# Order of the sines inside a half: two heads side by side, or one head after the other

## Chip, cores and metric

One core of a Trainium2 chip. The metric is the device time of the whole kernel in microseconds, as the median of several runs.

## What is computed

The input x has 16 batch elements of 512 tokens with 128 features. A small feed-forward block, an attention block and the feed-forward block again are added to x. The attention has 16 heads of 8 features, and its weights come from five sines in place of a softmax:

```python
sim = einsum('bhid,bhjd->bhij', q, k) / sqrt(8) / temp
for fi, freq in enumerate([31, 37, 41, 43, 47]):
    scores += alpha[:, fi] * sin(2*pi * sim / freq + phi[:, fi])
w = sigmoid(scores)
w = w / (w.sum(-1) + 1e-10)
out = layernorm(einsum('bhij,bhjd->bhid', w, v) @ Wo.T + bo)
x = x + out
```

## The kernel before

The batch elements follow one another (`row`, a loop over b). The 16 heads of one are worked on in two halves of 8 heads (`UNITS`). A *sine* here is the result for one head and one frequency: 512 x 512 numbers, as 128 partitions x 2048. A half has 40 of them, and the function `order` says which head and frequency stands at which of the 40 positions; PE, ScalarE and VectorE all read it.

- PE (`angle_set`, line 836) makes the angles of a sine in four matmuls of 128x512, one per bank of PSUM. Three banks form a *set*; there are two sets, used in turns, and 54 sets in a half (52 of three banks, two of two).
- ScalarE (`sines`, line 1306) takes the sine of one set in one instruction, so a sine instruction covers three quarters of a position. It writes into `sins`, a ring of 6 slots of 128x2048. Before the instruction in which position m begins, it waits until the slot of position m - 6 is free (`slot_freed`, line 1303).
- VectorE (`add_sines`, line 1731) adds the five sines of a head with four additions of 128x2048 into `acc`: sum = sum x ratio + sine. The first addition of a head takes two sines (positions with f = 0 and f = 1), so position f = 0 has none of its own. Between additions, at fixed positions, other work is written out (`first_half`, `second_half`): copies out of PSUM at position 3, at 13 in a second half, reciprocals at 10 and a product at 25 in a first half, the copy of the values at 22 or 20.
- After its 40 sines ScalarE takes the sigmoid of the 8 heads of the half (line 1335) and loads its function table before and after. VectorE meanwhile ends its additions and then does the layer norms (first half), or the next batch element's keys and queries (second half).
- PE multiplies the sigmoids with the values (`attend`, line 844). SP and POOL issue the loads of queries and keys, two heads at a time (`load_pair`).

The order before goes by pairs of heads: positions 0 to 3 of a pair are head 0 with frequencies 0 and 1, then head 1 with 0 and 1; from the third frequency on the two heads alternate. So an addition beyond a head's first one comes two additions after the one whose sum it takes, and it waits for that one:

```python
dve.wait_ge(b_sin, sine_ready(b, half, m) + SET_CREDIT)
...
    dve.wait_ge(b_fma, base + added(m) - 2)
    before = acc[:, unit, :]
```

At the start (`first_queries`, line 1520) VectorE writes the scaled queries of the first pair, one frequency at a time, before it begins with the additions.

Of the kernel before, what the change touches and what calls it, by code (L numbers as in the profile page):

```python
# [8 lines left out]
NF = len(FREQS)  # L9
# [8 lines left out]
UNITS = QPH * G  # L18
# [56 lines left out]
def build(nc, x, Wq, bq, Wk, bk, Wv, bv, Wo, bo, alpha, phi, temperature, gamma, beta,  # L75
# [4 lines left out]
    with ctx:  # L80
# [3 lines left out]
        def sem(name):  # L84
            return ctx.enter_context(nc.semaphore(name))
# [209 lines left out]
        b_fma = sem("b_sine_added")  # L295
# [118 lines left out]
        def order():  # L414


            head = [(0, 0), (0, 1), (1, 0), (1, 1)] + [(a, f) for f in range(2, NF) for a in range(2)]
            return [(2 * pair + a, f) for pair in range(UNITS // 2) for a, f in head]

        ADDS_HALF = UNITS * (NF - 1)  # L420
        ADDS_ROW = HALVES * ADDS_HALF
# [1 line left out]
        def added(m):  # L423


            return len([f for _, f in order()[:m + 1] if f > 0])

        def last_addition(unit):

            return added(max(m for m, (u, f) in enumerate(order()) if u == unit))  # L430

        def freed(m):

            return added(m + 1 if order()[m][1] == 0 else m)
# [13 lines left out]
        def sine_ready(b, half, m):  # L448

            return b * SETS_ROW + half * SETS_HALF + set_of(BLOCKS * m + BLOCKS - 1) + 1  # L450
# [932 lines left out]
        def _(dve):  # L1383
# [329 lines left out]
            def add_sines(b, half, beside):  # L1713


                base = b * ADDS_ROW + half * ADDS_HALF + SINE_CREDIT
                for m, (unit, f) in enumerate(order()):
                    q = half * QPH + unit // G
                    h = q * G + unit % G
                    beside(m)  # L1720
                    dve.wait_ge(b_sin, sine_ready(b, half, m) + SET_CREDIT)
                    if f == 0:
                        continue
                    if f == 1:

                        dve.wait_ge(b_pv, b * NQ + q - QPH + 1 + PV_CREDIT)
                        before = sins[:, (m - 1) % SINS, :]
                    else:
                        dve.wait_ge(b_fma, base + added(m) - 2)
                        before = acc[:, unit, :]  # L1730
                    ins = nc.vector.scalar_tensor_tensor(out=acc[:, unit, :], in0=before, scalar=ratio[:, h, f - 1:f],  # L1731
                                                         in1=sins[:, m % SINS, :], op0=ALU.mult, op1=ALU.add)
                    ins.then_inc(b_fma, 1)

            def row(b, first, further, more, last):
# [24 lines left out]
                def second_half(m):  # L1760
# [7 lines left out]
                    if m == 20 and not last:  # L1768
                        copy_values(b + 1, 0, BK_A)

                add_sines(b, 0, first_half)
                layer_norms(b, b, further, not first)
                if first:
                    split_keys(1)
                    split_queries(1)
                if further:
                    copy_x1_transposed(b)
                add_sines(b, 1, second_half)
                if further:
                    take_keys(b + FIRST, BK_A)  # L1780
# [108 lines left out]
```

## Time and profile before

| | |
|---|---|
| median of 3 runs | 2931.53 us (2930.41 to 2933.91) |
| profiled execution, its own time | 2930.05 us |
| its span (first to last instruction) | 2928.0 us |
| ScalarE busy | 2887.8 us, 99% |
| VectorE busy | 2731.4 us, 93% |
| PE busy (matmuls) | 2154.9 us, 74% |
| mean granted clock of TensorE | 0.941 |

The span is the time between the first and the last instruction of the profiled execution; its own time is a little longer, and it lies within the spread of the runs. Busy shares count an engine's instructions, not its waits.

### The profile page before, as it was taken

How to read it: one execution, taken by the hardware profiler on the slowest of the kernel's cores; microseconds unless marked ns; L12 is line 12 of the kernel's file. 1: busy time of each engine (PE TensorE's matmuls, PEld its weight loads, DVE VectorE, ACT ScalarE, POOL GpSimd, SP SyncE). 2: the span in 40 equal slices, each digit the busy share in tenths (PEclk: the TensorE clock that was granted, in tenths of full speed). 3: DMA queues.
4: the chain of work that ended last, by engine and by line, in shares of the span. 5: the costliest groups of instructions: out<-in, count | busy, mean ns of one | idle time of the engine just before them, and what ended most of it. 6: DMA issues, size and time to landing. Idle time of an engine off the chain costs nothing.

```text
span 2928.0 us, 31523 instructions
## 1 busy us (share of the span) xinstructions
PE 2154.9 (74%) x8679; PEld 1108.2 (38%) x8679; DVE 2731.4 (93%) x2374; ACT 2887.8 (99%) x2126; POOL 258.3 (9%) x373
## 2 busy tenths in 40 slices
PE   7677777768777777777687777777777777767677
PEld 5334333334333343333343333433334333334335
DVE  8899999999999999999999999999999999999787
ACT  7999999999999999999999999999999999999997
POOL 3010101001010100001000010010100101000000
PEclk9999998999999999999999999999999999999999
DMA  5475445564455654455644556544556445565331
GB/s 126 105 162 127 92 108 119 109 141 101 97 111 108 140 111 97 110 118 119 129 98 102 116 112 130 118 94 105 124 115 140 92 106 108 108 139 105 86 70 27
DMA packets 101620, 323.93 MB, mean 111 GB/s; under 512 B 37935, under 2 KB 40886, under 8 KB 79142
## 3 DMA queue, kind: packets, MB, share of 16 engines
q1 hardware_dynamic: 72438, 239.13, 33.2%
q0 software_dynamic: 28704, 84.04, 16.8%
q8 instruction: 23, 0.38, 0.1%
q10 hardware_dynamic: 432, 0.20, 0.0%
q14 instruction: 23, 0.19, 0.0%
HBM read 215.73 MB, written 101.84 MB: 108 GB/s over the span
## 4 chain that ended last, share of the span: by engine, by line
ACT 61%; issue 22%; DVE 10%; PE 4%; ACTq 1%; DMA 1%; SPq 1%; DVEq 0%; POOL 0%; POOLq 0%
ACT sins L1306 45%; ACT acc L1335 12%; DVE acc L1731 9%; PE ps L836 3%; ACT L1335 1%; ACT L1306 1%; ACTq L1304 1%; PE ps L736 0%; SPq L530 0%; PE ps L731 0%; DMA k_image<-k_sp 0%; ACT hc L1351 0%; ACT wa L1358 0%; PE ps L844 0%; DMA kt<-k_image 0%
## 5 line engine op out<-in xcount | busy, mean ns | idle before, releaser
L1306 ACT ACTIVATE sins<-ps 128x1536 f32<-128x1536 f32 (+1 forms) x1728 | 2304.6, 1521 | 7.3 <-PE ps L836 6.3
L836 PE MATMUL ps<-qt,kt 128*128 128x512 f32 x5120 | 1666.7, 435 | 554.5 <-ACT sins L1306 514.1
L1731 DVE SCALAR_TENSOR_TENSOR acc<-acc,ratio,sins 128x2048 f32<-128x2048 f32 x768 | 1749.5, 2344 | 1.2 <-ACT sins L1306 1.2
L836 PEld LDWEIGHTS ps<-qt,kt 128*128 128x128 f32 x5120 | 841.6, 190 | 1287.5 <-ACT sins L1306 1157.5
L1731 DVE SCALAR_TENSOR_TENSOR acc<-sins,ratio 128x2048 f32<-128x2048 f32 x256 | 594.0, 2340 | 120.7 <-ACT sins L1306 120.7
L1335 ACT ACTIVATE acc<-acc 128x2048 f32<-128x2048 f32 x255 | 465.4, 1900 | 0.4
L844 PE MATMUL ps<-acc,v_s 128*32 128x512 f32 x2296 | 314.9, 669 | 113.4 <-ACT acc L1335 111.4
L844 PEld LDWEIGHTS ps<-acc,v_s 128*32 128x32 f32 x2296 | 61.3, 121 | 330.1 <-ACT acc L1335 202.6
L1157 POOL DMA_DIRECT2D q_image<-q_hi x60 | 34.9, 581 | 1444.6 <-DMA kt<-k_image 1401.0
L742 PE MATMUL ps<-hTa,wqk 128*128 128x256 f32 x120 | 48.5, 520 | 95.6 <-DVE xk L1538 95.6
L1160 POOL DMA_DIRECT2D k_image<-k_sp x180 | 100.4, 565 | 3.9 <-issue 3.9
L1187 POOL TENSOR_TENSOR rs<-var,mhalf 128x8 f32<-128x8 f32 x16 | 26.6, 1663 | 609.4 <-DVE var L1414 609.4
L742 PEld LDWEIGHTS ps<-hTa,wqk 128*128 128x128 f32 x120 | 28.8, 254 | 107.7 <-DVE xk L1538 102.3
L1580 DVE SCALAR_TENSOR_TENSOR q_lo<-xq,s_f,q_hi 128x512 fp32r<-128x512 f32 x80 | 58.1, 745 | 0.2 <-DVEq L1585 0.2
L1115 POOL TENSOR_TENSOR rs_x<-var_x,mhalf 128x4 f32<-128x4 f32 x14 | 19.2, 1374 | 408.6 <-DVE var_x L1414 408.6
L748 PEld LDWEIGHTS ps<-wvT,hT 128*128 128x128 f32 x256 | 48.8, 190 | 11.5
L748 PE MATMUL ps<-wvT,hT 128*128 128x64 f32 x256 | 42.7, 248 | 0.0
L1335 ACT ACT_TABLE_LOAD x32 | 41.1, 1283 | 0.6
L1306 ACT ACT_TABLE_LOAD x32 | 41.1, 1283 | 0.6
L1408 DVE TENSOR_SCALAR wa<-xa,mv,rs 128x128 f32<-128x128 f32 x56 | 15.6, 343 | 25.0 <-POOL rs L1187 25.0
L1576 DVE TENSOR_SCALAR q_hi<-xq,s_f 128x512 fp32r<-128x512 f32 x75 | 34.8, 481 | 0.5
L1627 DVE COPY o_sb<-ps 128x512 f32<-128x512 f32 x32 | 21.9, 683 | 10.5 <-PE ps L844 10.5
(179 smaller groups left out, 751.6 us busy)
## 6 DMA issues: line engine op xcount, KB each, us to landing
qt<-q_image SPq DMA_DIRECT2D x504, 320.0 KB, 5.9
q_image<-q_hi POOLq DMA_DIRECT2D x60, 640.0 KB, 12.6
kt<-k_image SPq DMA_DIRECT2D x252, 128.0 KB, 6.7
k_image<-k_sp POOLq DMA_DIRECT2D x186, 128.0 KB, 15.8
q_image<-q_lo POOLq DMA_DIRECT2D x30, 640.0 KB, 12.7
xc<-x_scratch SPq DMA_DIRECT2D x16, 256.0 KB, 2.8
hT<-hTa SPq DMA_DIRECT2D x15, 256.0 KB, 2.4
oT_scratch<-o_sb SPq DMA_DIRECT2D x240, 16.0 KB
```

Of the source, the lines that this page charges most:

```text
L742: mm = nc.tensor.matmul(ps[:, bank, cols], weights[:, n, :], src[:, cols], start=True, stop=True)
L748: mm = nc.tensor.matmul(ps[:, bank, VH * t:VH * (t + 1)], hT[:, P * t:P * (t + 1)], wvT[:, VH * half:VH * (half + 1)], start=True, stop=True)
L836: mm = nc.tensor.matmul(ps[:, (s % SETS) * BANKS_SET + i, :], kt[:, slot, a, P * kb:P * (kb + 1)], qt[:, slot, f, :], start=True, stop=True)
L844: mm = nc.tensor.matmul(ps[R * g:R * (g + 1), BK_B, cols], v_flat[:, t, at:at + R], acc[:, q * G + g, L * t + cols.start:L * t + cols.stop ...
L1157: pool.dma_start(q_d[heads, HD * at:HD * (at + 1)].rearrange("h r f l -> h r (f l)"), src).then_inc(b_img[part], 16)
L1160: pool.dma_start(k_d[heads, c, HD * at:HD * (at + 1), :], k_sp[rows_p, n_k, :].bitcast(F32)).then_inc(b_img[part], 16)
L1304: act.wait_ge(b_t, n + 1)
L1306: act.activation(ring[:, at:at + hi - lo, :], ps[:, bank:bank + hi - lo, :], ACT.Sin, scale=-TWO_PI_DOWN).then_inc(b_sin, 1)
L1335: act.activation(acc[:, u, :], acc[:, u, :], ACT.Sigmoid, scale=scales[h]).then_inc(b_sig, 1)
L1576: nc.vector.tensor_scalar(q_hi[:, f, :], xq[:, :], s_f[:, f:f + 1], None, ALU.mult).then_inc(b_step, 1)
L1580: nc.vector.scalar_tensor_tensor(out=q_lo[:, f, :], in0=xq[:, :], scalar=s_f[:, f:f + 1], in1=q_hi[:, f, :].bitcast(F32), op0=ALU.mult, op ...
L1731: ins = nc.vector.scalar_tensor_tensor(out=acc[:, unit, :], in0=before, scalar=ratio[:, h, f - 1:f], in1=sins[:, m % SINS, :], op0=ALU.mul ...
```

## The change

`order` now runs through the heads, and through the five frequencies of each: all of head 0, then all of head 1, and so on. An addition beyond a head's first one now takes the sum of the addition directly in front of it, so the number it waits for goes up by one. PE and ScalarE read the same `order`; `freed`, `added` and `slot_freed` are worked out from it.

```diff
         def order():
-            head = [(0, 0), (0, 1), (1, 0), (1, 1)] + [(a, f) for f in range(2, NF) for a in range(2)]
-            return [(2 * pair + a, f) for pair in range(UNITS // 2) for a, f in head]
+            return [(unit, f) for unit in range(UNITS) for f in range(NF)]
...
                     else:
-                        dve.wait_ge(b_fma, base + added(m) - 2)
+                        dve.wait_ge(b_fma, base + added(m) - 1)
                         before = acc[:, unit, :]
```

## Rows read from the trace of the kernel before

**Rows 1.** Page, busy time: us (share of the span) xinstructions for each engine.

```profile
PE 2154.9 (74%) x8679; PEld 1108.2 (38%) x8679; DVE 2731.4 (93%) x2374; ACT 2887.8 (99%) x2126; POOL 258.3 (9%) x373
```

**Rows 2.** Page, chain that ended last: shares of the span by line.

```profile
ACT sins L1306 45%; ACT acc L1335 12%; DVE acc L1731 9%; PE ps L836 3%; ACT L1335 1%; ACT L1306 1%; ACTq L1304 1%; PE ps L736 0%; SPq L530 0%; PE ps L731 0%; DMA k_image<-k_sp 0%; ACT hc L1351 0%; ACT wa L1358 0%; PE ps L844 0%; DMA kt<-k_image 0%
```

**Rows 3.** Page, groups: line, engine, op, tiles, count | busy us, mean ns | idle before.

```profile
L1306 ACT ACTIVATE sins<-ps 128x1536 f32<-128x1536 f32 (+1 forms) x1728 | 2304.6, 1521 | 7.3 <-PE ps L836 6.3
...
L1731 DVE SCALAR_TENSOR_TENSOR acc<-acc,ratio,sins 128x2048 f32<-128x2048 f32 x768 | 1749.5, 2344 | 1.2 <-ACT sins L1306 1.2
...
L1731 DVE SCALAR_TENSOR_TENSOR acc<-sins,ratio 128x2048 f32<-128x2048 f32 x256 | 594.0, 2340 | 120.7 <-ACT sins L1306 120.7
L1335 ACT ACTIVATE acc<-acc 128x2048 f32<-128x2048 f32 x255 | 465.4, 1900 | 0.4
```

**Rows 4.** Timeline of ScalarE, whole halves: start us, length us, merged instructions.

```profile
218.91 72.04 ACT L1306 ACTIVATE sins<-ps 128x1536 f32<-128x1536 f32 x54
...
1025.65 71.90 ACT L1306 ACTIVATE sins<-ps 128x1536 f32<-128x1536 f32 x54
...
1115.17 72.05 ACT L1306 ACTIVATE sins<-ps 128x1536 f32<-128x1536 f32 x54
...
2727.47 72.03 ACT L1306 ACTIVATE sins<-ps 128x1536 f32<-128x1536 f32 x54
```

**Rows 5.** Timeline of VectorE, two halves: start, length, and idle before in brackets.

```profile
1029.91 2.35 DVE L1731 SCALAR_TENSOR_TENSOR acc<-sins,ratio 128x2048 f32<-128x2048 f32 x1 [1.81 <-ACT sins L1306]
1032.18 0.68 DVE L1627 COPY o_sb<-ps 128x512 f32<-128x512 f32 x1
1033.92 2.35 DVE L1731 SCALAR_TENSOR_TENSOR acc<-sins,ratio 128x2048 f32<-128x2048 f32 x1 [1.06 <-ACT sins L1306]
1036.19 13.66 DVE L1731 SCALAR_TENSOR_TENSOR acc<-acc,ratio,sins 128x2048 f32<-128x2048 f32 x6
...
1068.47 0.42 DVE L1610 TENSOR_TENSOR v_s<-ps,bv_bc 128x256 f32<-128x256 f32 x1
...
1086.90 4.61 DVE L1731 SCALAR_TENSOR_TENSOR acc<-sins,ratio 128x2048 f32<-128x2048 f32 x2
...
1119.43 2.35 DVE L1731 SCALAR_TENSOR_TENSOR acc<-sins,ratio 128x2048 f32<-128x2048 f32 x1 [2.13 <-ACT sins L1306]
...
1123.43 2.35 DVE L1731 SCALAR_TENSOR_TENSOR acc<-sins,ratio 128x2048 f32<-128x2048 f32 x1 [1.05 <-ACT sins L1306]
...
1177.02 4.60 DVE L1731 SCALAR_TENSOR_TENSOR acc<-sins,ratio 128x2048 f32<-128x2048 f32 x2
```

**Rows 6.** Timeline of ScalarE in narrow windows around 1177: instructions 45 and 46 on.

```profile
1175.71 1.46 ACT L1306 ACTIVATE sins<-ps 128x1536 f32<-128x1536 f32 x1
...
1177.20 2.79 ACT L1306 ACTIVATE sins<-ps 128x1536 f32<-128x1536 f32 x2
```

**Rows 7.** Timeline of VectorE: pairs in which the second waits for the first.

```profile
1018.38 0.35 DVE L1402 BATCH_NORM_AGGREGATE mv<-st_x 128x2 f32<-128x6 f32 x4
1018.84 0.17 DVE L1414 TENSOR_SCALAR var<-mv 128x8 f32<-128x8 f32 x1
...
1021.83 1.12 DVE L1697 SCALAR_TENSOR_TENSOR hc<-ps,mv,gb_bc 128x128 f32<-128x128 f32 x4
1023.06 1.15 DVE L1703 SCALAR_TENSOR_TENSOR xc<-hc,rs,xc 128x128 f32<-128x128 f32 x4
...
1106.68 0.38 DVE L1402 BATCH_NORM_AGGREGATE mv_x<-st_x 128x2 f32<-128x6 f32 x4 [0.15 <-DVE st_x L1395]
...
1139.28 0.18 DVE L1632 TENSOR_SCALAR den_row<-den_row 128x64 f32<-128x64 f32 x1
1139.50 0.55 DVE L1634 RECIPROCAL den_row<-den_row 128x64 f32<-128x64 f32 x1
```

**Rows 8.** Timelines of VectorE and of PE at the start.

```profile
33.84 0.75 DVE L1520 SCALAR_TENSOR_TENSOR qt<-acc 128x512 fp32r<-128x512 f32 x1
...
34.17 1.36 PE L836 MATMUL ps<-qt,kt 128*128 128x512 f32 x3
```

## The prediction

> **What bounds the kernel now.** I read the page first. ScalarE is busy for 99% of the span and VectorE for 93% [rows 1], and the chain that ended last runs mostly through ScalarE's sines and sigmoids, with 9% through VectorE's additions on line 1731 [rows 2]. So ScalarE sets the end, and VectorE is close enough behind to touch it somewhere. The groups show the two loads: 1728 sine instructions and 1024 additions of 2.34 us, and only the first addition of a head (256 of them) ever waits for ScalarE [rows 3].
>
> Then the timeline of ScalarE, one half of a batch element at a time. A second half's 54 sine instructions take 71.90 us, a first half's 72.05, and the first halves of batch elements 1 and 15 the same within 0.02 [rows 4]. The difference of 0.15 is small, but it says where the two engines meet. In the first half that starts at 1115.17, instruction 45 starts at 1175.71, which is (1175.71 - 1115.17) / 45 = 1.345 a piece; the next one should start at 1177.06 and starts at 1177.20 [rows 6]. Instruction 46 is the first that needs sine 35, and sine 35 takes the ring slot of sine 29, which in both orders is the last sine of head 5 and is freed by the half's 24th addition. That addition ends 0.08 into the next one (additions overlap by that much, below), so at 1177.02 + 0.08 = 1177.10 [rows 5]: ScalarE starts 0.10 after it. In the second half that starts at 1025.65, the 24th addition ends at 1086.98, that is at 61.33 of the half, and instruction 46 is due at 46 x 1.345 = 61.88: 0.45 to spare once the 0.10 is taken off [rows 4, 5]. So VectorE's 24th addition is at the limit in the first halves and 0.45 us off it in the second. Every delay of VectorE before that addition reaches ScalarE one for one in a first half, and less 0.45 in a second.
>
> VectorE, from its first addition to the last, is never short of sines except once: 1.06 and 1.05 us before the second addition, which in the old order is that of head 1 and needs sine 3 [rows 5]. Between halves it waits 1.81 and 2.13 us for the first sines [rows 5]; that is the slack of its other work.
>
> **The change, part by part.** No instruction is added or removed on any engine. Matmuls, sine instructions, pair loads and their waits come at the same positions, because pairs of heads still fill ten sines; only which head and frequency a position holds is new. The ring rule is stated by position and stays.
>
> *The wait.* The old order lets an addition wait for the one before the last. The additions then run with a pitch of (13.66 - 2.344) / 5 = 2.263 us [rows 3, 5], 0.081 less than one lasts: the next starts before the last has ended. In the new order the third, fourth and fifth frequency of a head wait for the addition directly in front. The trace holds no addition that does this, so I bound it by other VectorE pairs in which the second waits for the first's end. With this one wait alone: 1139.28 + 0.18 = 1139.46, next start 1139.50, a gap of 0.04 [rows 7]. With a second wait, long met, ahead of it: 1021.83 + 1.12 = 1022.95 to 1023.06, and 1018.38 + 0.35 = 1018.73 to 1018.84, a gap of 0.11 both times [rows 7]. With a semaphore operation between: 0.15 [rows 7]. An addition has two waits, for its sine (long met, as VectorE is behind) and then for the sum, in just the order of the pairs with 0.11. I take 0.105, so a waited addition starts 2.344 + 0.105 = 2.449 after the one before it, 0.186 later than now. The bounds are 0.035 (0.116 later) and 0.15 (0.231 later); below them, an overlap that stays (0).
>
> The Trainium skill, VectorE: DVE Perf Modes, section "The DRAIN you can't avoid", speaks against a cost: it reports eight copies in a row taking the same time with a semaphore after each as with one after the last, and so calls the semaphore free. By that rule the pitch would stay at 2.263 and the sum below would be about nothing; the trace here shows gaps of 0.04 to 0.15 in waited pairs where the unwaited additions overlap by 0.08, so I give it a small chance, as the second rival.
>
> *How many count.* Up to the 24th addition, heads 0 to 5 have 3 waited additions each, 18. Work written between two additions covers the wait: in a first half the copy at position 3 and the value copy at position 22, in a second half the copies at positions 3 and 13. That leaves 16: 16 x 0.186 = 2.98 us.
>
> *The idle time that goes.* In the new order the second addition needs sine 2, ready at once; the 1.05 us are saved. Net delay of the 24th addition: 2.98 - 1.05 = 1.93 us.
>
> *What it does to ScalarE.* First halves: already at the limit, so 1.93 each, 15 of them (batch elements 1 to 15). Second halves: 1.93 - 0.45 = 1.48 each, 14 of them (1 to 14). Batch element 15's second half lacks one value copy of 0.42 [rows 5], 0.34 net of overlap: 1.14. Batch element 0's second half lacks one copy of the kind that takes 0.68 [rows 5], 0.60 net of overlap, but also the cover of its wait: 1.48 - 0.60 + 0.19 = 1.07. Its first half has room, I take 0. Later sets don't add: additions 25, 26 and 27 follow the 24th by 2.26, 4.71 and 7.16 us, and the instructions that need them follow the 46th by 2.69, 5.38 and 8.07.
>
> *The start.* PE's instructions for the first sine with the fourth frequency come at position 3 instead of 6. Its queries are written at 33.84 + 0.75 = 34.59, while the matmuls of that place start at 34.17 [rows 8]: at most 0.42 us late, and later waits for loads may swallow it. I take 0.2.
>
> *What is late next.* The last addition ends 22 x 0.186 - 1.05 = 3.04 later after the half's start, ScalarE's sines end 1.93 or 1.48 later, so VectorE's work between the halves is 1.11 or 1.56 later against ScalarE. It has 1.81 and 2.13 [rows 5]: the next half still starts on time, and the loss is not carried over. Behind VectorE's waits nothing else is queued but its own copies, which PE needs several sets later.
>
> *Sum.* 15 x 1.93 + 14 x 1.48 + 1.14 + 1.07 + 0.2 = 28.95 + 20.72 + 2.41 = 52.1 us. The profiled execution took 2930.05 with a span of 2928.0, the median of the runs is 2931.53, 1.5 more. I forecast a span of 2980 and a time of 2931.5 + 52 = 2983.5, 1.8% slower. A measurement of this kernel tells about 0.2% (6 us) from no change.
>
> **Rivals.**
> 1. *The cheap wait.* The wait costs as with one wait, 0.116. The 24th addition is then 16 x 0.116 - 1.05 = 0.81 late: 15 x 0.81 + 14 x 0.36 = 17 us, 2949. For it: the gap of 0.04. Against it: the pairs with two waits.
> 2. *The wait is free* and the overlap stays. VectorE gains 1.05 per half, ScalarE loses only its stall of 0.145 in 15 first halves: 2 us less, 2929, not slower. It decides as soon as a waited addition costs under 1.05 / 16 = 0.066. ScalarE has no more to give: its sines last 71.90 without the stall.
> 3. *VectorE becomes the bound of the whole half.* With 0.231 per wait, 16 x 0.231 - 1.05 = 2.65 and 2.20: 15 x 2.65 + 15 x 2.20 + 0.2 = 73 us, 3005. From about 0.28 per wait the work between halves (6 waits more, 6 x 0.28 + 0.45 = 2.13) uses up its slack and the next half starts late too: 15 x 3.43 + 15 x 2.98 = 96 us, 3028. Against it: no gap over 0.15 in such a pair.
> 4. *Faster by more than 0.2%.* I find no mechanism worth over 2 us, since PE and the loads keep their positions.
>
> **How the numbers follow.** The forecast has 64%, the cheap wait 14%, the free wait 9%, VectorE as the bound or a dearer wait 10%, an unseen gain 3%. So slower 88%, the same 9%, faster 3%. The range runs from a little below the cheap wait to a little above 0.231 per wait: 2944 to 3008. That leaves out the free wait, the unseen gain and about half of the third rival, 17%.
>
> **What the profile after would show.** Additions of 2.34 us as now, but those that wait starting 0.10 after the end of the one in front instead of 0.08 before it, pitch 2.45. No idle 1.05 before the second addition. ScalarE's 54 sines in 73.9 to 74.0 us in first halves and about 73.4 in second ones, with its idle time put down to VectorE's line of additions. The first addition of a half still waiting for ScalarE, by about 0.6 us. Wrong would be: a pitch of 2.38 or 2.26, sines in 71.9, or VectorE not waiting at all at the start of a half. The weakest step is the gap, taken from smaller instructions.

## The result and the profile after

The changed kernel takes 2963.74 us (median of 4, 2961.06 to 2965.34) against 2930.97 before: a ratio of 1.011, with a 95% interval of 1.0098 to 1.0122, 32.8 us slower. It lies inside the range of 2944 to 3008 and on the forecast side, at 63% of the 52 us forecast.

The page after, with busy times, chain and the groups that answer to [rows 1 to 3]:

```profile
PE 2149.0 (73%) x8679; PEld 1108.3 (37%) x8679; DVE 2794.4 (94%) x2374; ACT 2896.8 (98%) x2126; POOL 258.0 (9%) x373
...
DVE acc L1730 32%; ACT sins L1305 28%; ACT acc L1334 7%; PE ps L843 4%; PE ps L835 2%; PE ps L741 1%; ACT L1334 1%; ACT L1305 1%; ACTq L1303 0%; SPq L529 0%; DVE hc L1650 0%; PE ps L726 0%; DVE xk L1537 0%; DMA k_image<-k_sp 0%; ACT wa L1357 0%
...
L1305 ACT ACTIVATE sins<-ps 128x1536 f32<-128x1536 f32 (+1 forms) x1728 | 2313.5, 1497 | 32.4 <-DVE acc L1730 17.2
...
L1730 DVE SCALAR_TENSOR_TENSOR acc<-acc,ratio,sins 128x2048 f32<-128x2048 f32 x768 | 1805.7, 2351 | 38.0 <-DVE acc L1730 1.0
...
L1730 DVE SCALAR_TENSOR_TENSOR acc<-sins,ratio 128x2048 f32<-128x2048 f32 x256 | 602.4, 2353 | 57.8 <-ACT sins L1305 57.8
```

VectorE's additions now make 32% of the chain where they made 9%, and the additions beyond a head's first one have 38.0 us of idle time in front of them where they had 1.2 [rows 3]. What ScalarE's sines wait for in the whole run (us in total, times, longest):

```profile
ACT sins L1305 <- DVE acc L1730: 17.2, 48, 0.9
ACT sins L1305 <- PE ps L835: 12.9, 25, 2.8
```

Before, the idle time in front of the sines was 7.3 us in all, 6.3 of it for PE [rows 3].

ScalarE in one second half and one first half of the loop, the answer to [rows 4, 6]:

```profile
1035.47 62.00 ACT L1305 ACTIVATE sins<-ps 128x1536 f32<-128x1536 f32 x46
1097.75 10.02 ACT L1305 ACTIVATE sins<-ps 128x1536 f32<-128x1536 f32 x8 [0.27 <-DVE acc L1730]
...
1125.39 2.79 ACT L1305 ACTIVATE sins<-ps 128x1536 f32<-128x1536 f32 x2
1128.34 52.75 ACT L1305 ACTIVATE sins<-ps 128x1536 f32<-128x1536 f32 x39 [0.15 <-PE ps L835]
1181.39 6.84 ACT L1305 ACTIVATE sins<-ps 128x1536 f32<-128x1536 f32 x5 [0.30 <-DVE acc L1730]
1188.55 9.08 ACT L1305 ACTIVATE sins<-ps 128x1536 f32<-128x1536 f32 x7 [0.32 <-DVE acc L1730]
1197.94 1.02 ACT L1305 ACTIVATE sins<-ps 128x1024 f32<-128x1024 f32 x1 [0.31 <-PE ps L835]
```

The second half's sines last 1097.75 + 10.02 - 1035.47 = 72.30 us, 0.40 more than before. The first half's last 1197.94 + 1.02 - 1125.39 = 73.57, 1.52 more than before, in four stops: two for VectorE (0.30 and 0.32) and two for PE (0.15 after two instructions, 0.31 before the last). Two sine instructions without a stop overlap by 1.46 - 1.345 = 0.115 [rows 4, 6], and each stop loses that too. VectorE in the same first half, the answer to [rows 5]:

```profile
1129.92 2.35 DVE L1730 SCALAR_TENSOR_TENSOR acc<-sins,ratio 128x2048 f32<-128x2048 f32 x1 [1.22 <-ACT sins L1305]
1132.31 2.35 DVE L1730 SCALAR_TENSOR_TENSOR acc<-acc,ratio,sins 128x2048 f32<-128x2048 f32 x1
1134.58 0.68 DVE L1626 COPY o_sb<-ps 128x512 f32<-128x512 f32 x1
1135.18 4.73 DVE L1730 SCALAR_TENSOR_TENSOR acc<-acc,ratio,sins 128x2048 f32<-128x2048 f32 x2
1139.83 2.34 DVE L1730 SCALAR_TENSOR_TENSOR acc<-sins,ratio 128x2048 f32<-128x2048 f32 x1
1142.21 7.13 DVE L1730 SCALAR_TENSOR_TENSOR acc<-acc,ratio,sins 128x2048 f32<-128x2048 f32 x3
...
1181.31 7.13 DVE L1730 SCALAR_TENSOR_TENSOR acc<-acc,ratio,sins 128x2048 f32<-128x2048 f32 x3
```

The idle time before the second addition is gone: it starts 0.04 after the first's end. Three waited additions take 7.13, a pitch of (7.13 - 2.35) / 2 = 2.39. The 24th addition ends at 1181.31 + 7.13 = 1188.44, and ScalarE's instruction 46 starts 0.11 later.

So the 1.52 of this half can be followed. VectorE's first addition starts 1129.92 - 1125.39 = 4.53 after the half's first sine, where it was 1119.43 - 1115.17 = 4.26 [rows 4, 5]: 0.27 later, which is the first stop for PE (0.15 + 0.115). Instruction 46 starts 1188.55 - 1125.39 = 63.16 after the half's first sine, where it was 1177.20 - 1115.17 = 62.03 [rows 4, 6]: 1.13 later, that 0.27 and 0.86 from the waits. The last stop, 0.31 + 0.115, makes about the rest. The stop of 0.30 is before instruction 41. The slot that it needs is that of position 25, which the new order frees with the 21st addition and the old one with the 20th. That adds nothing to the time here, because the 24th addition still comes after it and sets when instruction 46 starts.

In the batch elements that are written out after the loop (13 to 15), VectorE's rows look otherwise:

```profile
2547.48 2.34 DVE L1730 SCALAR_TENSOR_TENSOR acc<-sins,ratio 128x2048 f32<-128x2048 f32 x1
2549.93 7.26 DVE L1730 SCALAR_TENSOR_TENSOR acc<-acc,ratio,sins 128x2048 f32<-128x2048 f32 x3
```

There the pitch is (7.26 - 2.35) / 2 = 2.455, and the first waited addition starts 0.11 after the end of the one in front (2547.48 + 2.34 to 2549.93).

### The profile page after: what moved, and what is told of

Same layout as the page of the kernel before. It is cut to its first block, busy times and chain, and to the rows that moved or that the text cites. A ratio compares the mean times of both kernels' runs of the same rounds, so it can differ in the third digit from the quotient of the medians.

```text
span 2962.2 us, 31509 instructions
## 1 busy us (share of the span) xinstructions
PE 2149.0 (73%) x8679; PEld 1108.3 (37%) x8679; DVE 2794.4 (94%) x2374; ACT 2896.8 (98%) x2126; POOL 258.0 (9%) x373
## 4 chain that ended last, share of the span: by engine, by line
ACT 37%; DVE 33%; issue 19%; PE 8%; DMA 1%; SPq 1%; ACTq 1%; DVEq 0%; POOL 0%; POOLq 0%
DVE acc L1730 32%; ACT sins L1305 28%; ACT acc L1334 7%; PE ps L843 4%; PE ps L835 2%; PE ps L741 1%; ACT L1334 1%; ACT L1305 1%; ACTq L1303 0%; SPq L529 0%; DVE hc L1650 0%; PE ps L726 0%; DVE xk L1537 0%; DMA k_image<-k_sp 0%; ACT wa L1357 0%
## 5 line engine op out<-in xcount | busy, mean ns | idle before, releaser
L1730 DVE SCALAR_TENSOR_TENSOR acc<-acc,ratio,sins 128x2048 f32<-128x2048 f32 x768 | 1805.7, 2351 | 38.0 <-DVE acc L1730 1.0
L1730 DVE SCALAR_TENSOR_TENSOR acc<-sins,ratio 128x2048 f32<-128x2048 f32 x256 | 602.4, 2353 | 57.8 <-ACT sins L1305 57.8
L843 PE MATMUL ps<-acc,v_s 128*32 128x512 f32 x2296 | 308.2, 660 | 127.2 <-ACT acc L1334 126.4
L1626 DVE COPY o_sb<-ps 128x512 f32<-128x512 f32 x32 | 21.9, 684 | 7.9 <-PE ps L843 7.9
```

Source lines behind the costliest of these rows:

```text
L843: mm = nc.tensor.matmul(ps[R * g:R * (g + 1), BK_B, cols], v_flat[:, t, at:at + R], acc[:, q * G + g, L * t + cols.start:L * t + cols.stop ...
```

## The experiments

Each ran beside the kernel before on the same chip.

**1. The wait without the new order.** Old order, but each addition beyond a head's first waits for the one directly in front:

```diff
-                        dve.wait_ge(b_fma, base + added(m) - 2)
+                        dve.wait_ge(b_fma, base + added(m) - 1)
```

> The old order, but every addition beyond a head's first one waits for the addition directly in front (a wait that the old order does not need). Theory (the cost is the wait, not the order): up to the 24th addition 17 waits in a first half and 18 in a second, without the 1.05 us that the new order saves. In the loop over batch elements 1 to 12 a wait costs 0.122 (pitch 2.385 against 2.263), in the batch elements written out (13 to 15) 0.19: about 12 x (2.1 + 1.75) + 3 x (3.2 + 3.0) + 3 for batch element 0, some 68 us, 2999 us, and up to 5 more if PE is late at the start of first halves again. Rival (the order itself costs, by another path of the ring or of PE): 2931 us.

Measured: 3012.89 us, ratio 1.0286 (1.0272 to 1.0300), 82 us slower. VectorE in the loop, and what ScalarE waits for in the whole run:

```profile
1151.11 14.29 DVE L1731 SCALAR_TENSOR_TENSOR acc<-acc,ratio,sins 128x2048 f32<-128x2048 f32 x6
```

```profile
ACT sins L1306 <- DVE acc L1731: 49.3, 56, 1.1
ACT sins L1306 <- PE ps L836: 21.9, 48, 1.6
```

Six additions that took 13.66 [rows 5] take 14.29, a pitch of 2.39. In the old order the addition directly in front belongs to the other head, so this is the price of the wait and not of using the result in front. The order is the old one, and the wait alone costs more than the whole change: the idle time is not saved, and 17 or 18 waits are exposed where the new order has 16. The rival falls. The theory is about 9 to 14 us short. ScalarE's waits for PE have grown as well, to 21.9 us from 6.3 before [rows 3], and they probably make the difference; no run separates them from the rest.

**2. The same wait, only behind the 24th addition.**

```diff
-                        dve.wait_ge(b_fma, base + added(m) - 2)
+                        dve.wait_ge(b_fma, base + added(m) - (1 if unit >= UNITS - 2 else 2))
```

> The same, but only the additions of the last two heads of a half wait for the one directly in front: 6 waits, all behind the 24th addition. Theory (only what is late at the 24th addition reaches ScalarE): no change, 2931 us within 3. Rival (VectorE's total work bounds the half, so that every wait counts): 6 x 0.122 in 26 halves and 6 x 0.19 in 6, some 26 us, 2957 us.

Measured: 2934.06 us, ratio 1.0012 (1.0003 to 1.0021), 3 us, at the edge of what was expected and far from 26. VectorE at the end of a second half:

```profile
1074.84 13.66 DVE L1731 SCALAR_TENSOR_TENSOR acc<-acc,ratio,sins 128x2048 f32<-128x2048 f32 x6
1088.41 4.61 DVE L1731 SCALAR_TENSOR_TENSOR acc<-sins,ratio 128x2048 f32<-128x2048 f32 x2
1093.06 14.29 DVE L1731 SCALAR_TENSOR_TENSOR acc<-acc,ratio,sins 128x2048 f32<-128x2048 f32 x6
```

The last pair's six additions take 14.29 like those of experiment 1, the pair before still 13.66. The waits are there, and of their 26 us some 3 reach the end. What makes these 3 stays open. So it isn't VectorE's total that counts but how late it is at the 24th addition.

**3. The new order without the wait.** The additions take no running sum (the sine takes its place, so the sums are left out) and write to two tiles in turns, except in batch element 0 and the last head. The wait for PE, which still reads the tile of the half before, follows the tile (not shown):

```diff
+                    apart = not (isinstance(b, int) and b == 0) and unit < UNITS - 1
+                    to = unit + 1 if apart and f % 2 else unit
...
+                    elif apart:
+                        dve.wait_ge(b_fma, base + added(m) - (1 if (unit, f) == (UNITS - 2, NF - 1) else 2))
+                        before = sins[:, m % SINS, :]
...
-                    ins = nc.vector.scalar_tensor_tensor(out=acc[:, unit, :], ...
+                    ins = nc.vector.scalar_tensor_tensor(out=acc[:, to, :], ...
```

> The new order, with additions of the same size that take the sine twice in place of the running sum (so the sums are left out: the weights come from the last sine alone, except in batch element 0 and the last head of a half) and write alternately to two tiles, so that none has to wait for the one in front before the last two heads. Theory (the wait for the sum is the whole cost of the new order): pitch 2.263 again, sines 71.9 us in all halves of batch elements 1 to 15, 2930 us. Rival (the order costs by itself): 2960 us or more.

Measured: 2930.76 us, ratio 0.9998 (0.9989 to 1.0007). A first half's sines, and VectorE's first six additions after the copy of that half:

```profile
1117.35 71.90 ACT L1305 ACTIVATE sins<-ps 128x1536 f32<-128x1536 f32 x54
```

```profile
1126.75 13.65 DVE L1735 SCALAR_TENSOR_TENSOR acc<-sins,ratio 128x2048 f32<-128x2048 f32 x6
```

72.05 [rows 4] has become 71.90 and the pitch is (13.65 - 2.35) / 5 = 2.26 again. With the wait gone the new order costs nothing, and even ScalarE's small stop of before is gone. The order is cleared; the wait for the sum, with what it sets off, is the whole cost.

**4. Where the wait sits.** The built programs of the two forms differ (this is read in the programs; a trace doesn't show it). In the loop the wait for the sine is carried by the register operation that works out the next threshold, and the addition itself carries the wait for the sum. In the written-out batch elements the wait for the sum sits on a semaphore instruction of its own ahead of the addition. An operation between the two waits, `alone`, which increments a semaphore, moves it onto the addition there too:

```diff
                     else:
+                        if isinstance(b, int):
+                            alone(dve, "vector")
                         dve.wait_ge(b_fma, base + added(m) - 1)
```

> The new order; in the batch elements written out (0, 13, 14, 15) a semaphore operation stands between the wait for the sine and the wait for the sum, so that the sum's wait is carried by the addition itself, as it is in the loop. Theory (in the written-out batch elements the wait for the sum sits on an instruction of the sequencer ahead of the addition, and that costs 0.07): pitch there 2.385 in place of 2.455, 16 x 0.07 = 1.1 us less in each of their halves from batch element 13 on and in the second of 0, 8 us in all, 2956 us. Rival (the loop's cheaper wait has another cause, such as thresholds in registers): 2964 us, or more by the added operations.

Measured: 2954.23 us, ratio 1.0085 (1.0071 to 1.0099), 9.5 us less than the changed kernel. VectorE in a written-out batch element:

```profile
2721.13 2.35 DVE L1732 SCALAR_TENSOR_TENSOR acc<-sins,ratio 128x2048 f32<-128x2048 f32 x1
2723.51 7.13 DVE L1732 SCALAR_TENSOR_TENSOR acc<-acc,ratio,sins 128x2048 f32<-128x2048 f32 x3
```

The pitch is 2.39 in place of 2.455. The six halves of batch elements 13 to 15 take 7.8 us less together; 3.0 of that fall to the one half in which PE had been late. So the same pair of waits costs 0.12 or 0.19 per addition, by which of them the addition carries.

**5. PE's clock at the start of a first half.** Nine small matmuls on PE while it waits for the keys:

```diff
                     if half == 1 and further:
+                        pe.wait_ge(b_sig, b * UNITS_ROW + UNITS + 2)
+                        keep_warm(9, BK_B, ident)
                         pe.wait_ge(b_xk, b + FIRST + 1)
```

> The new order, with 9 matmuls of 128x128 into a free bank on PE after the second sigmoid of each second half in which it then waits for the keys, so that it is not idle for 8.4 us before the projection and the products with the sigmoids. Theory (the 0.6 us by which most first halves in the loop exceed the 0.9 of the wait come from PE, which starts that work late and at a granted clock of 0.50): first halves near 74.3 us between table loads in place of 74.9, some 6 us less in all, 2958 us. Rival (the 0.6 come from VectorE or from the end of the first half, and have nothing to do with the clock at its start): 2964 us, first halves at 74.9.

Measured: 2958.44 us, ratio 1.0093 (1.0078 to 1.0109), some 5 us less than the changed kernel; the intervals of the two ratios overlap, so the time alone doesn't show a gain. PE at the end of a second half: first before the change, then after it, then after it with the added matmuls (line 707; each of the nine shows as two).

```profile
1105.81 2.07 PE L742 MATMUL ps<-hTa,wqk 128*128 128x256 f32 x4 [7.24 <-DVE xk L1538]
1107.81 3.97 PE L844 MATMUL ps<-acc,v_s 128*32 128x512 f32 x24
1112.11 1.06 PE L844 MATMUL ps<-acc,v_s 128*32 128x512 f32 x8 [0.33 <-ACT acc L1335]
```

```profile
1117.20 2.07 PE L741 MATMUL ps<-hTa,wqk 128*128 128x256 f32 x4 [8.42 <-DVE xk L1537]
1119.21 4.90 PE L843 MATMUL ps<-acc,v_s 128*32 128x512 f32 x32
```

```profile
1109.60 4.21 PE L707 MATMUL ps<-cst 128*128 128x128 f32 x18 [4.54 <-ACT acc L1336]
1113.61 1.91 PE L741 MATMUL ps<-hTa,wqk 128*128 128x256 f32 x4
1115.45 2.78 PE L843 MATMUL ps<-acc,v_s 128*32 128x512 f32 x24
1118.61 1.07 PE L843 MATMUL ps<-acc,v_s 128*32 128x512 f32 x8 [0.38 <-ACT acc L1336]
```

Before, PE has the keys 8.26 us after ScalarE's sines end (at 1097.55), does the first 32 products in 3.97 + 1.06 and has 0.33 to spare in between, waiting for a sigmoid. After, VectorE is later, PE gets the keys 9.43 us after the sines' end (at 1107.77) and has nothing to spare: it does the 32 products in 4.90 without a wait. Stretches of both kernels from the keys on (PE, its loads, VectorE, ScalarE and POOL busy, then the granted clock of TensorE and the DMA share), before first, then after:

```profile
1105.80:1109.60 3.80, 3.79 (x16) 1.65 (x20) 3.58 (x15) 3.80 (x3) 1.40 (x1) 0.50 0.18 68
1109.60:1113.10 3.50, 3.17 (x28) 0.51 (x20) 3.46 (x9) 3.50 (x3) 0.00 (x0) 0.91 0.00 1
```

```profile
1117.20:1121.00 3.80, 3.79 (x16) 1.66 (x20) 3.58 (x15) 3.80 (x3) 1.40 (x1) 0.50 0.18 68
1121.00:1125.00 4.00, 4.00 (x36) 1.19 (x32) 3.96 (x10) 3.98 (x3) 0.00 (x0) 0.90 0.00 1
```

In both, the stretch of 3.80 us from the keys on has a granted clock of 0.50, the lower of the two levels (1.2 of 2.4 GHz), behind an idle time of 7 to 8 us. Before, that was hidden by the time to spare. The added matmuls themselves run at 0.50 and the projection behind them at 0.51 (1113.60 to 1115.40), the products then at 1.00 (1115.40 to 1118.30). The 24 products take 2.78 in place of 3.97, and PE waits for ScalarE again (0.38), with the keys no earlier (9.57 after the sines' end). The stop of ScalarE for PE after two instructions, which 7 of the loop's 12 first halves have after the change (0.15 to 0.54 us), is in none of them now. The stop before the last instruction is in 6 of 12 with the change and still in 4 here. In the changed kernel the granted clock of the last 2 us is 0.50 to 0.53 in five of the six halves that have this stop and 0.78 in the sixth; in the other six it is 1.00 in five and 0.61 in one. Of each kind one:

```profile
1196.90:1199.00 2.10, 1.00 (x2) 0.28 (x2) 2.10 (x2) 1.78 (x3) 0.00 (x0) 0.50 0.20 54
```

```profile
1558.50:1560.60 2.10, 0.74 (x2) 0.30 (x2) 2.10 (x2) 2.08 (x4) 0.00 (x0) 1.00 0.35 101
```

(The first half has the stop, the second doesn't.) What makes the clock fall there in some halves and not in others stays open.

From the start of the table load before a first half's sines to that of the one behind them it was 73.39 us before, 74.79 after the change and 74.36 here (means of the loop's 12 first halves), with seven at 74.2; the wait alone, 73.39 + 0.90, makes 74.29. In experiment 4, whose loop is that of the changed kernel, the mean is 74.61, and four first halves have a stop after two instructions. So PE's share differs from run to run without a change, and the added matmuls took 0.25 to 0.43 us per first half, 3 to 5 us in all. That they take away the early stop is shown; how much time that is worth is known only roughly.

**6. A version that takes the best of both.** Old order, with three sines of head 0 at the start of a half:

```diff
-            return [(2 * pair + a, f) for pair in range(UNITS // 2) for a, f in head]
+            first = [(0, 0), (0, 1), (0, 2), (1, 0), (1, 1), (0, 3), (1, 2), (0, 4), (1, 3), (1, 4)]
+            return first + [(2 * pair + a, f) for pair in range(1, UNITS // 2) for a, f in head]
...
-                        dve.wait_ge(b_fma, base + added(m) - 2)
+                        dve.wait_ge(b_fma, base + added(order().index((unit, f - 1))))
```

> The old order, except that the first pair of a half starts with three sines of head 0, so that VectorE's second addition needs sine 2 and not sine 3; two of the pair's additions then wait for the one directly in front. Theory (the saved idle time is worth 1.05 - 0.13 and the two waits cost 2 x 0.122, so the 24th addition comes 0.7 us earlier and the ring no longer stops ScalarE): first halves at 73.2 us in place of 73.37, 15 x 0.15 = 2 us less, 2929 us, too little to be told from the kernel before by its time. Rival (the two waits cost more than the idle time): first halves above 73.4, 2933 us or more.

Measured: 2930.71 us, ratio 0.9996 (0.9987 to 1.0005). A first half's sines:

```profile
1117.16 71.89 ACT L1307 ACTIVATE sins<-ps 128x1536 f32<-128x1536 f32 x54
```

The stop is gone, as expected, and the half is no shorter than that. Over the run this is worth 2 us, all that ScalarE had to give here, and the measured time can't tell 2 us from none.

## Why the prediction came out as it did

**The mechanism held.** VectorE's additions kept their length within 0.013 us (2.351 and 2.353 on average against 2.344 and 2.340 [rows 3]), the saved 1.05 us were saved, the 24th addition set the time of ScalarE's instruction 46, and the loss went into the sines of both halves. Experiments 1 and 3 show that the wait is the cost and the order isn't; experiment 2 shows that the place counts.

**The term that was mis-sized is the gap of a waited addition.** I took 0.105 everywhere, from pairs with two waits [rows 7]. Measured is 0.10 in the batch elements written out (2.455 - 2.351), and 0.04, the first rival's price, in the loop, where 12 of the 16 batch elements are. The prediction named a pitch of 2.38 as a sign of being wrong, and by that sign it was wrong in the loop. Reading the number of waits in the source was not enough; which one the instruction carries decides (experiment 4). In the loop the wait makes 2.385 - 2.263 = 0.122 per addition (2.385 is the 2.39 above, on average), so 16 x 0.122 - 1.05 = 0.90 was due for a first half and 0.45 for a second, where 1.93 and 1.48 were forecast. Second halves lose 0.40, 4.9 us over the 12. Written out, batch elements 13 and 14 lose 2.05 (with a stop of 0.47 for PE in it) and 1.34, near the 1.48 forecast. Batch element 15's second half loses 0.42 where 1.14 was forecast: there the kernel before already stops for PE, by 0.33, in front of instruction 46.

**One step failed.** I wrote that behind VectorE's waits nothing is queued but its own copies, which PE needs several sets later. But PE's projection waits for the keys that VectorE takes right after its last addition, and the products with the sigmoids stand behind it. That VectorE would be later against ScalarE there, by 1.56 us at most, was worked out, and the keys came 9.43 - 8.26 = 1.17 later. That PE had only some tenths to spare there, with a granted clock of 0.50 in the 3.80 us from the keys on, was not seen. Together with the stop at the end of a half it costs about 0.5 us per first half (74.79 - 74.29), and the added matmuls took the part at the start away (experiment 5). Why PE is also late at the end of some halves is not known.

**The sum.** Over the loop, first halves lose 16.7 us (12 x 0.90 = 10.8 from the wait, 5.9 beside it) and second halves 4.9. Batch element 0's second half loses 1.0, batch elements 13 to 15 together 11.4, of which 3.8 in one half where PE is late as well. The start adds 0.05 where 0.2 was forecast. That is 34.0; the two profiled executions are 2964.41 - 2930.05 = 34.4 apart. The first rival with PE's part added is thus nearer than the forecast: the cheap wait was given 14%, but its 17 us leave out that the written-out batch elements pay the full price.

Part of the agreement is luck. For batch element 0's second half 1.07 was forecast, from VectorE. Its sines took 73.11 us before and 74.06 after, and all stops in it are for PE in both kernels. In experiments 3 and 4 the same half takes 76.15 and 72.87, so the 1.0 says nothing of the wait. PE's lateness, which the sum left out, made some 9 us of the 34 (an estimate: 5.9 in the loop, 1.0 in batch element 0, and 1.9 and 0.7 in the two late halves of 13 and 14 against their neighbours). Without it the change would have cost about 25 us, half of the forecast.

**The rule that spoke against a cost.** The Trainium skill, VectorE: DVE Perf Modes, section "The DRAIN you can't avoid", reports the same time for eight copies in a row with a semaphore after each as with one after the last. Here an addition that waits for the one in front starts 0.12 or 0.19 us later than one that doesn't, a pitch of 2.385 or 2.455 against 2.263. The measurement decides for this kernel: at 24 such waits per half the change costs 1.1%.

## What to carry to other kernels

When two engines run neck and neck, a few hundredths of a microsecond per instruction on the second one reach the time, but only up to the point where the first one last needs it: find that point in the ring and count what is late there. A chain of operations on one engine in which each takes the last one's result is better mixed with another, independent one, where the waits then allow it; the two heads side by side did that, and were worth 1% here. Before pricing a wait by rows of the trace, see which instruction carries it, and whether loop and written-out code carry it alike.

## What the runs showed of the hardware

- A waited addition on VectorE starts 0.04 us after the end of the one in front where it carries that wait itself (pitch 2.39, loop and experiment 4), and 0.10 where the wait sits on a semaphore instruction ahead of it (pitch 2.455); without a wait it starts 0.08 before that end (pitch 2.263). The Trainium skill, Perfetto Trace Analysis, section "Per-engine timelines", draws a VectorE instruction's wait in a queue behind the decoder, and a sequencer-only instruction's wait in the sequencer itself. The smaller gap where the addition carries the wait fits that drawing; no run here shows the queue itself.
- TensorE comes out of an idle time of 7 to 8 us at a granted clock of 0.50, in both kernels, the whole measured stretch of 3.80 us from there on. The 24 products with the sigmoids take 3.97 us in the kernel before, and 2.78 behind nine small matmuls, at a granted clock of 1.00. Those matmuls were worth some 3 to 5 us of the changed kernel, without being of any use to what it computes.
